# Attention and mixture of experts on one core: experts by chunk for both halves of the tokens, and gates sent through memory

## The chip, the cores and the metric

The kernel runs on one core of a Trainium2 chip. The metric is device microseconds (us) of one execution, the median of repeated runs. Engine names: PE is TensorE (matmul), PEld its weight loads, DVE is VectorE, ACT is ScalarE, POOL is GpSimd, SP is SyncE, whose queue issues nearly all transfers.

## The reference, cut to what matters

`x` is 1024 tokens of width 256. An attention block comes first, then the block that the change touches:

```
mod = silu(c) @ wmod                      # shifts, scales and gates for both blocks
x = x + ga * attention(layernorm(x) * (1 + ca) + sa)   # 16 heads of 128, window of 64 keys, rope,
                                                       # low-rank terms on q, k, v and output
h = layernorm(x) * (1 + cb) + sb
scores = softmax(h @ gate_w.T)            # 8 experts
w, idx = top_k(scores, 2);  w = w / sum(w)
y = sum over the two chosen experts e:  w_e * (silu(h @ w1[e]) * (h @ w3[e])) @ w2[e]   # 176 columns each
shared = (silu(h @ sw1) * (h @ sw3)) @ sw2                                              # 352 columns
x = x + gb * (y + shared)
```

The kernel computes all experts for all tokens and multiplies with a gate that is zero for the experts not chosen.

## The kernel before

All products in single precision are made from a high and a low part: for `a @ b` PE runs three matmuls (high by high, high by low, low by high). A part in high is a copy to a rounded type (ACT), a part in low a subtraction (POOL for weights, DVE for data).

There is no scheduler at run time. Each engine works down a list written out by hand: `PE_ORDER`, `ACT_ORDER`, `DVE_ORDER`, `POOL_ORDER`, `SP_ORDER`. An entry such as `O2.7` is step O, number 2, of pair 7 of heads; entries `.8` belong to the end. Semaphores order the engines among each other; a wait holds everything behind it in its list.

Attention goes over 8 pairs of heads. On PE: Q is a projection of q or k (six matmuls of 128x512), V of v, S the scores, T the transposes of the probabilities, O the product with v (O0 and O1, or O2 and O3, are the two heads of one half; the second of them waits for the first through `o_first`), W the output projection (four per pair, all through one bank `W_BANK`, so W waits until DVE has added the one before to `res`), G and P the low-rank terms. On ACT: E is the exponential, T the copy of the transposed probabilities to `probs_t`, O the division by the sum, X the high part of the head output; on DVE XL is its low part, which W needs.

The end comes in two halves of 512 tokens (n // 2 in Z steps). DVE: ZV the variance, ZN the normalisation; ACT: ZR the square root between them; PE: Z the transposes; ACT: ZK and ZH the scaled copies; DVE: ZL the low part. LG makes the logits on PE and subtracts the maximum on DVE, GX is the exponential on ACT, GA the choice of two experts (19 small DVE operations for each half), GI and GC lay the gates in high and low part into `g_cat`, GG transposes them on PE, GK copies them to `gate_t`.

The experts' inner columns and the shared ones lie in 14 chunks of 128 columns (`CH`), the first 3 (`SHARED`) without a gate. Before, unit n is chunk n % 14 of half n // 14: all 14 chunks for the first half of the tokens, then all again for the second, 28 units. A unit is FU on PE (12 matmuls of 128x512 and, in the 22 gated units, one more of 96x512 that spreads the gate of each column's expert over the partitions, L1140), SI on ACT (silu), FM on DVE (one product, or two in a gated unit: with the other projection, then with the gate, both read from PSUM banks), HI on ACT and FL on DVE (high and low part), FD on PE (12 matmuls of 128x256 that add up in two banks). UH and UL split the unit's first weights, DH and DL its second weights, each once per unit, so every chunk is loaded (LU, LN on SP) and split twice. FU of unit n waits for FM of unit n - 2, FD(n) is two FU later. After unit 13, Y and YA on DVE scale the first half and add the residual, Y on SP stores it; after unit 27 the second half follows.

Of the kernel before, what the change touches and what calls it, by code (L numbers as in the profile page):

```python
# [49 lines left out]

PE_ORDER = schedule("""
    Q0.0 Q1.0 G0.1 G1.1 V0.0 V1.0 Q2.0 Q3.0 Q4.0 Q5.0 Q6.0 Q7.0 Q0.1 G2.1 S0.0 Q1.1 Q2.1
    S1.0 V2.0 V3.0 P0.0 T0.0 V0.1 Q3.1 V1.1 T1.0 Q4.1 Q5.1 O0.0 Q6.1 P0.1 O1.0 S0.1 G0.2
    W0.0 G1.2 Q7.1 V2.1 T2.0 Q0.2 W1.0 G2.2 T3.0 Q1.2 O2.0 S1.1 O3.0 G0.3 V3.1 Q2.2 Q3.2
    T0.1 Q4.2 W2.0 Q5.2 T1.1 V0.2 P0.2 W3.0 G1.3 Q6.2 T2.1 Q7.2 G2.3 O0.1 S0.2 O1.1 Q0.3
    Q1.3 W0.1 Q2.3 T3.1 V1.2 Q3.3 O2.1 S1.2 O3.1 V2.2 T0.2 Q4.3 T1.2 V3.2 W1.1 G0.4 Q5.3
    V0.3 W2.1 G1.4 P0.3 O0.2 S0.3 O1.2 Q6.3 W3.1 V1.3 T2.2 Q7.3 W0.2 G2.4 Q0.4 T3.2 Q1.4
    V2.3 T0.3 O2.2 S1.3 O3.2 P0.4 G0.5 W1.2 Q2.4 Q3.4 W2.2 Q4.4 T1.3 Q5.4 W3.2 Q6.4 V3.3
    O0.3 S0.4 O1.3 G1.5 T2.3 V0.4 Q7.4 Q0.5 W0.3 T3.3 G2.5 Q1.5 O2.3 S1.4 O3.3 G0.6 Q2.5
    V1.4 W1.3 V2.4 Q3.5 T0.4 V3.4 Q4.5 Q5.5 W2.3 P0.5 T1.4 V0.5 W3.3 T2.4 G1.6 Q6.5 G2.6  # L60
    O0.4 S0.5 O1.4 Q7.5 Q0.6 W0.4 T3.4 V1.5 Q1.6 T0.5 Q2.6 Q3.6 O2.4 S1.5 O3.4 Q4.6 W1.4
    Q5.6 T1.5 Q6.6 O0.5 S0.6 O1.5 Q7.6 T2.5 V2.5 W2.4 G0.7 V3.5 G1.7 W3.4 T3.5 V0.6 Q0.7
    T0.6 W0.5 G2.7 Q1.7 P0.6 O2.5 S1.6 O3.5 V1.6 T1.6 W1.5 Q2.7 Q3.7 W2.5 T2.6 Q4.7 W3.5
    V2.6 V3.6 O0.6 S0.7 O1.6 P0.7 Q5.7 Q6.7 W0.6 Q7.7 T3.6 W1.6 V0.7 O2.6 T0.7 O3.6 S1.7
    V1.7 T1.7 W2.6 O0.7 W3.6 O1.7 V2.7 T2.7 V3.7 W0.7 T3.7 W1.7 O2.7 O3.7 W2.7 Z0.8 Z1.8
    W3.7 FU0.8 LG0.8 Z2.8 FU1.8 FU2.8 Z3.8 FD0.8 LG1.8 GG0.8 FD1.8 FU3.8 FD2.8 FU4.8 FU5.8 GG1.8 FD3.8
    FD4.8 FU6.8 FD5.8 FU7.8 FU8.8 FD6.8 FU9.8 FD7.8 FU10.8 FD8.8 FU11.8 FD9.8 FU12.8 FD10.8 FU13.8 FD11.8 FU14.8
# [17 lines left out]
    ZH1.8 ZR1.8 SI0.8 UH2.8 ZK2.8 ZH2.8 HI0.8 GX0.8 SI1.8 UH3.8 SI2.8 ZK3.8 ZH3.8 HI1.8 UH4.8 GI0.8 DH2.8
    GK0.8 GX1.8 HI2.8 DH3.8 SI3.8 UH5.8 DH4.8 GI1.8 HI3.8 SI4.8 UH6.8 HI4.8 SI5.8 GK1.8 UH7.8 DH5.8 HI5.8
    DH6.8 SI6.8 UH8.8 DH7.8 HI6.8 SI7.8 UH9.8 HI7.8 SI8.8 UH10.8 DH8.8 HI8.8 SI9.8 UH11.8 DH9.8 HI9.8 SI10.8
    UH12.8 DH10.8 HI10.8 SI11.8 UH13.8 DH11.8 HI11.8 SI12.8 UH14.8 DH12.8 HI12.8 SI13.8 UH15.8 DH13.8 HI13.8 SI14.8 UH16.8
    DH14.8 HI14.8 SI15.8 UH17.8 DH15.8 HI15.8 SI16.8 UH18.8 DH16.8 HI16.8 SI17.8 UH19.8 DH17.8 HI17.8 SI18.8 UH20.8 DH18.8
# [20 lines left out]
    FM1.8 GA2.8 ZL3.8 GC0.8 FL1.8 LG1.8 FM2.8 GA3.8 FL2.8 GA4.8 GA5.8 FM3.8 GC1.8 FL3.8 FM4.8 FL4.8 FM5.8  # L110
    FL5.8 FM6.8 FL6.8 FM7.8 FL7.8 FM8.8 FL8.8 FM9.8 FL9.8 FM10.8 FL10.8 FM11.8 FL11.8 FM12.8 FL12.8 FM13.8 FL13.8
    FM14.8 FL14.8 FM15.8 Y0.8 FL15.8 YA0.8 FM16.8 FL16.8 FM17.8 FL17.8 FM18.8 FL18.8 FM19.8 FL19.8 FM20.8 FL20.8 FM21.8
    FL21.8 FM22.8 FL22.8 FM23.8 FL23.8 FM24.8 FL24.8 FM25.8 FL25.8 FM26.8 FL26.8 FM27.8 FL27.8 Y1.8 YA1.8
# [1257 lines left out]
```

## Time and profile before

| | us |
|---|---|
| median of 3 runs | 460.47 (459.85 to 461.49) |
| the profiled execution | 460.7 |
| its span, first to last instruction | 458.9 |
| PE busy | 429.2 (94%) |
| DVE / ACT / POOL busy | 298.7 / 262.2 / 233.5 |

The profiled execution's time is 1.8 us above its span, and 0.2 us above the median. Busy time of PE counts pipelined matmuls whose ends overlap; the pace is seen from the distance of their starts.

### The profile page before, as it was taken

The numbers are of one execution on the slowest core, as the hardware profiler recorded it, in microseconds if no ns is written. First come the engines' busy times: TensorE is split into PE (matmuls) and PEld (weight loads), VectorE is DVE, ScalarE is ACT, GpSimd is POOL, SyncE is SP. The second block draws the span as 40 slices with busy tenths as digits, with TensorE's granted clock in tenths as the row PEclk, the third lists the DMA queues.
The fourth block names the chain that finished last, engine by engine and source line by source line (L and its number), as shares of the span: only waits on it lengthen the run. The fifth ranks groups of instructions, "written<-read, shape, count | busy, mean of one in ns | idle before, by whom it ended". The sixth has DMA issues, their size and how long they took to land.

```text
span 458.9 us, 9830 instructions
## 1 busy us (share of the span) xinstructions
PE 429.2 (94%) x3738; PEld 379.4 (83%) x3738; DVE 298.7 (65%) x540; ACT 262.2 (57%) x691; POOL 233.5 (51%) x176
## 2 busy tenths in 40 slices
...
GB/s 234 353 121 36 35 50 67 36 70 54 77 0 14 116 3 24 90 14 109 10 2 1 59 25 4 51 53 1 31 60 62 89 113 120 106 97 121 87 52 46
DMA packets 15902, 30.88 MB, mean 67 GB/s; under 512 B 2096, under 2 KB 8368, under 8 KB 15856
## 3 DMA queue, kind: packets, MB, share of 16 engines
...
q10 hardware_dynamic: 256, 0.39, 0.3%
q14 instruction: 16, 0.13, 0.1%
...
## 4 chain that ended last, share of the span: by engine, by line
PE 82%; DVE 10%; ACT 3%; issue 2%; DMA 2%; SPq 0%; DVEq 0%; ACTq 0%
PE bank L1014 52%; PE bank L1156 8%; PE bank L1213 7%; PE bank L1174 7%; PE bank L1186 3%; DMA lora_raw<-in_lora_pairs 2%; PE bank L1033 1%; PE bank L1140 1%; PE bank L1203 1%; DVE q_t L762 1%; DVE res L746 1%; PE bank L1044 1%; DVE rot L728 1%; DVE small L698 0%; PE bank L1115 0%
## 5 line engine op out<-in xcount | busy, mean ns | idle before, releaser
L1014 PE MATMUL bank<-hi_t,w_hi 128*128 128x512 f32 x240 | 97.9, 408 | 3.3 <-DVE lo_t L839 1.4
L1014 PE MATMUL bank<-lo_t,w_hi 128*128 128x512 f32 x240 | 94.8, 395 | 0.0
L1014 PE MATMUL bank<-hi_t,w_lo 128*128 128x512 f32 x240 | 94.6, 394 | 0.0
L480 POOL TENSOR_TENSOR w_lo<-w_raw,w_hi 128x640 fp32r<-128x640 f32 x28 | 44.0, 1572 | 68.3 <-ACT w_hi L642 68.3
L1014 PEld LDWEIGHTS bank<-hi_t,w_hi 128*128 128x128 f32 x240 | 45.8, 191 | 13.0 <-issue 5.2
L586 ACT ACTIVATE probs<-probs,neg_max 128x128 f32<-128x128 f32 x128 | 49.7, 393 | 11.6 <-DVE neg_max L925 11.5
L1014 PEld LDWEIGHTS bank<-hi_t,w_lo 128*128 128x128 f32 x240 | 45.5, 190 | 10.8
L1014 PEld LDWEIGHTS bank<-lo_t,w_hi 128*128 128x128 f32 x240 | 45.9, 191 | 7.2
L423 POOL TENSOR_TENSOR w_lo<-w_raw,w_hi 128x512 fp32r<-128x512 f32 x24 | 31.0, 1296 | 26.5 <-ACT w_hi L523 26.4
L485 POOL TENSOR_TENSOR wo_lo<-wo_raw,wo_hi 128x256 fp32r<-128x256 f32 x28 | 30.7, 1098 | 26.6 <-ACT wo_hi L649 26.6
L600 ACT ACTIVATE probs<-probs,row_inv 128x128 f32<-128x128 f32 x128 | 40.5, 391 | 5.6 <-DVE row_inv L932 5.2
L1213 PEld LDWEIGHTS bank<-probs_t,v_sb 64*128 64x128 f32 x320 | 38.0, 187 | 6.2 <-issue 3.8
L1213 PE MATMUL bank<-probs_t,v_sb 64*128 64x128 f32 (+1 forms) x320 | 42.4, 277 | 0.1
L654 ACT ACTIVATE rot<-bank 128x512 f32<-128x512 f32 x28 | 16.7, 598 | 41.3 <-PE bank L1140 35.9
L1014 PE MATMUL bank<-wo_hi,o_hi 128*128 128x256 f32 x128 | 37.1, 290 | 2.4 <-DVE o_lo L935 2.0
L447 POOL TENSOR_TENSOR q_t<-rot 128x512 f32<-128x512 f32 x16 | 20.6, 1285 | 36.9 <-issue 14.8
L1014 PE MATMUL bank<-w_hi,hi_t 128*128 128x256 f32 x128 | 37.7, 295 | 0.2
L595 ACT ACTIVATE probs_t<-bank 128x512 f32<-128x512 f32 x32 | 19.0, 593 | 32.1 <-PE bank L1213 17.3
L922 DVE TENSOR_TENSOR probs<-bank,mask_sb 128x512 f32<-128x512 f32 x32 | 22.0, 687 | 23.2 <-PE bank L1174 14.5
L1203 PE MATMUL bank<-probs_t,v_sb 64*128 64x128 f32 x256 | 37.0, 285 | 0.0
L1014 PE MATMUL bank<-wo_lo,o_hi 128*128 128x256 f32 x128 | 36.4, 284 | 0.0
L1014 PE MATMUL bank<-wo_hi,o_lo 128*128 128x256 f32 x128 | 36.4, 284 | 0.0
...
## 6 DMA issues: line engine op xcount, KB each, us to landing
...
w_raw<-in_w_qkv SPq DMA_DIRECT2D x8, 768.0 KB, 5.8
wo_raw<-in_w_down SPq DMA_DIRECT2D x28, 128.0 KB, 2.0
...
wo_raw<-in_w_o SPq DMA_DIRECT2D x8, 256.0 KB, 2.6
...
rot<-in_w_mod SPq DMA_DIRECT2D x2, 512.0 KB, 9.7
out_y<-v_sb SPq DMA_DIRECT2D x4, 256.0 KB, 2.3
```

Of the source, the lines that this page charges most:

```text
L423: pool.tensor_tensor(out=w_lo[:, p % 2, :, cols], in0=w_raw[:, p % 2, :, cols], in1=w_hi[:, p % 2, :, cols].bitcast(f32), op=ALU.subtract) \
L447: pool.tensor_tensor(out=place(first, slot), in0=by_half_block(rot[:, n % 2, 0]), in1=by_half_block(rot[:, n % 2, 3]), op=ALU.subtract).th ...
L480: pool.tensor_tensor(out=w_lo[:, 0, n % 2, 0:UPW], in0=raw_up(n), in1=w_hi[:, 0, n % 2, 0:UPW].bitcast(f32), op=ALU.subtract).then_inc(up_ ...
L485: pool.tensor_tensor(out=wo_lo[:, 0, n % 2], in0=raw_down(n), in1=wo_hi[:, 0, n % 2].bitcast(f32), op=ALU.subtract) \
L586: last = act.activation(probs[:, n % 2, b * 128:b * 128 + 128], probs[:, n % 2, b * 128:b * 128 + 128], ACT.Exp, bias=neg_max[:, n % 2, b: ...
L600: last = act.activation(view, view, ACT.Identity, scale=row_inv[:, n % 2, b:b + 1])
L922: dve.tensor_tensor(out=probs[:, n % 2], in0=S_BANK[n % 2][:, :], in1=mask_sb[:, n // 2], op=ALU.add).then_inc(masked, 1)
L1014: last = pe.matmul(dst, lhs(a, at), rhs(b, at), start=n == 1, stop=n == 3 * len(contraction), **more)
L1156: last = pe.matmul(dst, act_parts[a][:, n % 2, b * 128:b * 128 + 128], wo_parts[w][:, 0, n % 2], start=n % CH == a == w == b % 2 == 0, sto ...
L1174: last = pe.matmul(S_BANK[of][64 * c:64 * c + 64, b * 128:b * 128 + 128], q_t[rows, slot, part, q0:q0 + 64], seen_keys(rows, slot, part, 4 ...
L1203: return pe.matmul(O_BANK[h][:, cols], v_sb[0:64, slot, 4 * group + b, h * 128:h * 128 + 128], probs_t[0:64, h, cols], start=head == b == ...
L1213: return pe.matmul(O_BANK[h][:, cols], v_sb[64:128, slot, max(4 * group + j - 1, 0), h * 128:h * 128 + 128], probs_t[64:128, h, cols], sta ...
```

## The change

1. Units. A unit is now a chunk and a half: first the three shared chunks for the first half, then for the second, then each gated chunk for both halves in turn (`UNITS`). The outputs of the second half get banks 2 and 3 of their own. Weights lie in four slots (`SLOTS`), are loaded and split once per chunk, 14 times in place of 28; UH waits until both halves have used the slot. The high and low parts of the last 128 columns of `w_up` (the selector of L1140) are gone.
2. Gates. GX and GA run once, over the 64 columns of all tokens, after both halves' logits. GG transposes the gates to 8 rows of 512 in the bank of a unit that follows, GK copies them to `gates_sb` (8 partitions). DW on SP stores these 8 rows to memory (`gate_rows`) and waits for it; GD loads them back as `gate_tiles`, each row read once per partition that needs it: 11 tiles of 128 x 1024, 512 KB each, in a ring of four, in one or two transfers each. FM's second product reads that tile in place of a PSUM bank. L1140, GI, GC, ZM and `g_cat` are gone.
3. FM also waits for FL of unit n - 2, S0.0 for two operations on the gates of the residual, and DW, GD bring waits to SP.
4. ZW on ACT calls a square root early, before ZR0.0. In ACT's list ZR0 now stands ahead of X2.7 and X3.7, and GX, which now has the exponential of both halves, runs once.
5. Both outputs are scaled and stored at the end: Y0 YA0 Y1 YA1 follow the last FL.
6. All five lists are written anew, for attention too. In the attention of PE's list O0 and O1, O2 and O3 now stand next to each other, where another step stood between them in 15 of 16 cases (S in 12 of them), and the first four Q come first.

The end of PE's list before and after:

```diff
-    V1.7 T1.7 W2.6 O0.7 W3.6 O1.7 V2.7 T2.7 V3.7 W0.7 T3.7 W1.7 O2.7 O3.7 W2.7 Z0.8 Z1.8
-    W3.7 FU0.8 LG0.8 Z2.8 FU1.8 FU2.8 Z3.8 FD0.8 LG1.8 GG0.8 FD1.8 FU3.8 FD2.8 FU4.8 FU5.8 GG1.8 FD3.8
-    FD4.8 FU6.8 FD5.8 FU7.8 FU8.8 FD6.8 FU9.8 FD7.8 FU10.8 FD8.8 FU11.8 FD9.8 FU12.8 FD10.8 FU13.8 FD11.8 FU14.8
+    V1.7 T1.7 W2.6 O0.7 O1.7 W3.6 V2.7 V3.7 W0.7 T2.7 W1.7 T3.7 O2.7 O3.7 Z0.8 Z1.8 W2.7
+    W3.7 LG0.8 FU0.8 FU1.8 Z2.8 Z3.8 FU2.8 LG1.8 FD0.8 FU3.8 FU4.8 FD1.8 FU5.8 GG0.8 FD2.8 FD3.8 GG1.8
+    FD4.8 FU6.8 FU7.8 FD5.8 FU8.8 FD6.8 FU9.8 FD7.8 FU10.8 FD8.8 FU11.8 FD9.8 FU12.8 FD10.8 FU13.8 FD11.8 FU14.8
...
     FU23.8 FD21.8 FU24.8 FD22.8 FU25.8 FD23.8 FU26.8 FD24.8 FU27.8 FD25.8 FD26.8 FD27.8
```

ACT's new list at the end of attention and the start of the experts:

```diff
+    E2.7 E3.7 O2.7 O3.7 X0.7 X1.7 ZW0.8 V2.7 V3.7 UH3.8 T2.7 DH0.8 DH1.8 T3.7 ZR0.8 X2.7 X3.7
+    ZK0.8 ZK1.8 ZH0.8 ZH1.8 DH2.8 DH3.8 ZR1.8 SI0.8 SI1.8 ZK2.8 ZK3.8 ZH2.8 ZH3.8 HI0.8 SI2.8 HI1.8 GX0.8
+    HI2.8 SI3.8 SI4.8 HI3.8 SI5.8 UH4.8 GK0.8 HI4.8 HI5.8 DH4.8 GK1.8 SI6.8 UH5.8 SI7.8 DH5.8 HI6.8 HI7.8
+    SI8.8 UH6.8 HI8.8 SI9.8 DH6.8 HI9.8 SI10.8 UH7.8 HI10.8 SI11.8 DH7.8 HI11.8 SI12.8 UH8.8 HI12.8 SI13.8 DH8.8
```

Two parts of DVE's new list:

```diff
+    FM2.8 LG1.8 FL1.8 GA0.8 FL2.8 GA1.8 FM3.8 GA2.8 FM4.8 FL3.8 FM5.8 FL4.8 FL5.8 FM6.8 FM7.8 FL6.8 FL7.8
...
+    FM25.8 FL25.8 FM26.8 FL26.8 FM27.8 FL27.8 Y0.8 YA0.8 Y1.8 YA1.8
```

The new list of SP at the same place, and then the code:

```diff
+    LDW0.7 LDL0.8 LU2.8 LU1.8 LU0.8 LN1.8 LN0.8 LU3.8 LN3.8 LN2.8 LU4.8 LN4.8 LU5.8 LN5.8 DW0.8 GD0.8 GD1.8
+    GD2.8 GD3.8 LU6.8 LN6.8 LU7.8 LN7.8 GD4.8 LU8.8 LN8.8 GD5.8 LU9.8 LN9.8 GD6.8 LU10.8 LN10.8 GD7.8 LU11.8
...
+UNITS = ([(c, h) for h in range(2) for c in range(SHARED)]
+         + [(c, h) for c in range(SHARED, CH) for h in range(2)])
+LAST_OF = {c: u for u, (c, h) in enumerate(UNITS)}
...
+        gates_sb = lora_raw[0:E, :]
+        gate_tiles = (q_t[:, 1, 0, :], q_t[:, 1, 1, :], cos_sb[:, :], sin_sb[:, :])
...
+                if kind == "DW":
+                    sp.wait_ge(gates_kept, 2)
+                    sp.dma_start(gate_rows, gates_sb).then_inc(gates_out, 16)
+                    sp.wait_ge(gates_out, 16)
+                if kind == "GD":
...
+                        sp.wait_ge(act_done, LAST_OF[SHARED + n - 4] + 1)
+                    for e, lo, hi in gate_spans(n):
+                        sp.dma_start(gate_tiles[n % 4][lo:hi],
+                                     gate_rows[e:e + 1].broadcast_to([hi - lo, T])) \
+                            .then_inc(ld_gate[n % 4], 16)
...
-                if gated(n):
-                    pe.wait_ge(gates_kept, 2 if n >= 6 else 1)
-                    last = pe.matmul(bank[6 + n % 2][:, :], w_hi[0:96, 0, n % 2, 512:UPW],
-                                     gate_t[:, half], start=True, stop=True)
+                    if m and routed(u) in (1, 2):
+                        pe.wait_ge(gates_kept, routed(u))
...
+                        dve.wait_ge(mul_done, routed(n))
+                        dve.wait_ge(ld_gate[j % 4], gates_loaded(j))
                         dve.tensor_tensor(out=act_raw[:, n % 2], in0=up_gated[:, n % 2],
-                                          in1=bank[6 + n % 2][:, :], op=ALU.mult).then_inc(act_done, 1)
+                                          in1=gate_tiles[j % 4][:, at], op=ALU.mult) \
+                            .then_inc(act_done, 1)
...
+                    act.wait_ge(ld_up[n % SLOTS], n // SLOTS * 16 + 16)
...
+                        act.wait_ge(up_ready, LAST_OF[n - SLOTS] + 1)
...
-                    dve.wait_ge(down_done, CH * (n + 1))
+                    dve.wait_ge(down_done, 2 * CH - 1 + n)
```

## Rows read from the trace of the kernel before

**Rows 1.** The page's span, and busy time by engine.

```profile
span 458.9 us, 9830 instructions
PE 429.2 (94%) x3738; PEld 379.4 (83%) x3738; DVE 298.7 (65%) x540; ACT 262.2 (57%) x691; POOL 233.5 (51%) x176
```

**Rows 2.** Stretches: length, each engine's busy us, granted PE clock, DMA share, GB/s.

```profile
28.00:60.00 32.00, 29.79 (x250) 24.13 (x251) 26.95 (x41) 12.28 (x34) 19.30 (x14) 1.00 0.18 63
307.30:354.00 46.70, 40.20 (x253) 35.51 (x253) 34.99 (x100) 28.91 (x46) 11.90 (x9) 0.93 0.15 45
312.00:317.80 5.80, 5.49 (x32) 5.10 (x32) 2.16 (x6) 2.88 (x6) 0.00 (x0) 0.71 0.00 1
337.40:340.10 2.70, 2.70 (x13) 2.70 (x14) 1.69 (x7) 2.09 (x4) 0.00 (x0) 0.50 0.55 170
358.50:448.20 89.70, 89.70 (x500) 77.97 (x499) 44.14 (x63) 45.22 (x80) 55.22 (x41) 1.00 0.31 95
```

**Rows 3.** PE's waits from 307.3 to 354 us: total, times, longest; first two of seven.

```profile
PE bank L1014 <- DVE o_lo L935: 2.0, 1, 2.0
PE bank L1014 <- DVE lo_t L839: 1.4, 1, 1.4
```

**Rows 4.** Chain that ended last, in order of time: starts of FU, gated, then ungated units.

```profile
370.46 2.78 PE bank L1014 x12
...
374.91 2.78 PE bank L1014 x12
...
392.49 2.75 PE bank L1014 x12
...
396.67 2.75 PE bank L1014 x12
```

**Rows 5.** PE's timeline: O then S; O2.7 then O3.7; the first transposes Z0, Z1.

```profile
235.22 0.32 PE L1213 MATMUL bank<-probs_t,v_sb 64*128 64x64 f32 x1
...
236.48 1.98 PE L1174 MATMUL bank<-k_t,q_t 64*64 64x128 f32 x64
...
307.30 0.32 PE L1213 MATMUL bank<-probs_t,v_sb 64*128 64x64 f32 x1
...
308.69 0.37 PE L1203 MATMUL bank<-probs_t,v_sb 64*128 64x128 f32 x1
...
314.34 1.97 PE L1115 MATMUL bank<-id_sb,q_t 128*128 128x128 f32 x8 [0.29 <-DVE q_t L687]
```

**Rows 6.** ACT's timeline: copy T3.7, X2.7 and X3.7, the table and square root ZR0.

```profile
305.30 0.60 ACT L595 ACTIVATE probs_t<-bank 128x512 f32<-128x512 f32 x1 [0.67 <-PE bank L1186]
310.05 1.08 ACT L607 ACTIVATE o_hi<-bank 128x512 fp32r<-128x512 f32 x2 [4.15 <-PE bank L1213]
311.15 1.28 ACT L557 ACT_TABLE_LOAD   x1
312.45 0.20 ACT L557 ACTIVATE small<-small 128x4 f32<-128x4 f32 x1
```

**Rows 7.** DVE's timeline: the variance ahead of ZR0, a gate step, FL27, Y1, YA1.

```profile
309.99 0.17 DVE L677 TENSOR_SCALAR small<-small 128x4 f32<-128x4 f32 x1
...
328.06 0.19 DVE L883 TENSOR_REDUCE small<-small 128x4 f32<-128x32 f32 x1 [0.65 <-ACT small L625]
...
451.14 0.69 DVE L986 TENSOR_TENSOR w_lo<-rot,w_hi 128x512 fp32r<-128x512 f32 x1 [0.70 <-ACT w_hi L662]
453.68 1.29 DVE L993 TENSOR_TENSOR v_sb<-bank,mod_b 128x512 f32<-128x512 f32 x2 [1.85 <-PE bank L1156]
454.88 1.28 DVE L1001 TENSOR_TENSOR v_sb<-v_sb,res 128x512 f32<-128x512 f32 x2
```

**Rows 8.** DMA issues: count, KB of one, median us from issue to landing.

```profile
w_raw<-in_w_qkv SPq DMA_DIRECT2D x8, 768.0 KB, 5.8
wo_raw<-in_w_down SPq DMA_DIRECT2D x28, 128.0 KB, 2.0
...
out_y<-v_sb SPq DMA_DIRECT2D x4, 256.0 KB, 2.3
...
cos_sb<-in_cos_t SPq DMA_DIRECT2D x1, 512.0 KB, 9.9
```

More of the change, by code:

```diff
@@ L85 @@
[L85 to L89, printed above, removed]
@@ L110 @@
[L110 to L113, printed above, removed]
+    QA0.0 QA1.0 QA2.0 QA3.0 G0.1 R0.0 QA4.0 QA5.0 M0.0 M1.0 QA6.0 N0.0 QA7.0 N1.0 QA0.1 QA1.1 R1.0
@@ new lines @@
+    W1.7 ZV0.8 ZN0.8 XL2.7 XL3.7 W2.7 ZL0.8 ZL1.8 W3.7 ZV1.8 LG0.8 ZN1.8 FM0.8 FM1.8 ZL2.8 ZL3.8 FL0.8
+    FM2.8 LG1.8 FL1.8 GA0.8 FL2.8 GA1.8 FM3.8 GA2.8 FM4.8 FL3.8 FM5.8 FL4.8 FL5.8 FM6.8 FM7.8 FL6.8 FL7.8
+    FM8.8 FL8.8 FM9.8 FL9.8 FM10.8 FL10.8 FM11.8 FL11.8 FM12.8 FL12.8 FM13.8 FL13.8 FM14.8 FL14.8 FM15.8 FL15.8 FM16.8
+    FL16.8 FM17.8 FL17.8 FM18.8 FL18.8 FM19.8 FL19.8 FM20.8 FL20.8 FM21.8 FL21.8 FM22.8 FL22.8 FM23.8 FL23.8 FM24.8 FL24.8
+    FM25.8 FL25.8 FM26.8 FL26.8 FM27.8 FL27.8 Y0.8 YA0.8 Y1.8 YA1.8
@@ L321, in place, with up_banks, routed, gate_spans @@
                 "p u (b i) -> p u b i", b=4)
-        def raw_up(n):
-            return w_raw[:, n % 4 // 2, n % 2, 0:UPW]
-        def raw_down(n):
-            return wo_raw[:, n % 4 // 2, n % 2]
-        def up_banks(n):
-            return (bank[6], bank[7]) if n < 2 else (bank[2 + 2 * (n % 2)], bank[3 + 2 * (n % 2)])
-        def gated(n):
-            return n // CH * (CH - SHARED) + n % CH - SHARED + 1 if n % CH >= SHARED else 0
+        def up_banks(u):
+            return (bank[2], bank[3]) if u == 1 else (bank[6 - 2 * (u % 2)], bank[7 - 2 * (u % 2)])
+        def routed(u):
+            return max(u - 2 * SHARED + 1, 0)
+        def gate_spans(j):
+            of = [(j * 128 + i) // FI for i in range(128)]
+            return [(e, of.index(e), 128 - of[::-1].index(e)) for e in sorted(set(of))]
+        def gates_loaded(j):
+            return 16 * sum(len(gate_spans(i)) for i in range(j % 4, j + 1, 4))
         @block.sync
```

355 lines of the change are left out of this document (163 added, 192 removed).

## The prediction

> **What bounds the kernel now.** I read the page first: PE is busy 429.2 of 458.9 us, no other engine above 65% [rows 1]. That figure counts overlapping matmuls, so I went on to the stretches, to see where PE has gaps. From 358.5 to 448.2 us, the experts, PE is busy without a gap at full clock, while DVE, ACT and POOL work 44, 45 and 55 of 90 us, and the transfers take 0.31 of the DMA engines [rows 2]: there only what PE is given to do sets the time. The stretch between, from the end of W1.7 (307.3 us, where O2.7 starts [rows 5]) to the start of FU6 (354.0 us), is another thing: 46.7 us with 40.2 busy, so 6.5 us idle, and the granted clock averages 0.93 [rows 2]. The waits name the places, o_lo (W2.7 behind X and XL) and lo_t (FU0 behind ZL) first [rows 3]. From 28 to 60 us PE is idle for 2.2 us, and DVE works 27 of 32 us [rows 2]: the first rotations.
>
> **The change part by part.**
>
> *The gate matmul goes.* In the chain a gated unit takes 374.91 - 370.46 = 4.45 us from FU to FU, one without a gate 396.67 - 392.49 = 4.18 [rows 4]. All 22 go: 22 x 0.27 = 5.9 us off the path. The new GG transposes are as many as the old, so I price them alike.
>
> *Weights split once.* It halves work of ACT and POOL, both idle for a third of the stretch or more beside a PE without gaps [rows 2]. Worth nothing by itself. PE hides it, and with a unit at 4.18 us it still does: DVE's 44 us and ACT's 45 were for 90 us, and 5.9 us less leaves them about half idle.
>
> *The stretch 307.3 to 354.* Z0 starts 314.34 - 307.30 = 7.0 us after W1.7's end [rows 5]. Between, the variance is done at 309.99 + 0.17 = 310.16 [rows 7], ACT then finishes X2 and X3, loads the table and takes the root from 312.45 [rows 6]: 2.3 us in which nothing else is missing. ZW loads the table earlier, and ZR0 stands ahead of X2: Z0 comes 4.7 us after W1.7. In the new order PE has T3.7 (four transposes, about 0.5: a quarter of the 1.97 for eight after the clock had fallen [rows 5]), then waits about 0.65 for ACT's copy (0.60 [rows 6]), O2 and O3 need 1.39 + 1.26 = 2.65 [rows 5]; at 3.8 it waits 0.9 for Z0. W2 no longer waits for XL, which runs while Z0 and Z1 do, but W3, now right behind W2, waits for DVE's addition, about 0.8 (an operation of this shape takes 0.69 [rows 7] and a handover). LG0, FU1 and FU2 cover the chain of the second half, ZV1 to ZL3, which before had only LG0 and part of an FU in front. So 6.5 us of waits become about 2.4: 4.1 less. After its waits the clock had fallen: 0.71 over 5.8 us and 0.50 (the lower level, 1.2 GHz) over 2.7 [rows 2], together 0.29 x 5.8 + 0.5 x 2.7 = 3.0 us lost. Fewer waits, but not none: I take half of that back, 1.5. Sum 5.6 us; bounds nothing (the same waits elsewhere) and 9.5 (no waits, full clock).
>
> The rule on table loads: the row shows 1.28 us for the load, and the root starts 1.30 after the load does [rows 6]. The Trainium skill, "ScalarE: Activation LUTs", section "What ACT_TABLE_LOAD costs", gives 1283 ns and another 1380 ns for draining, 2.66 us in all, for every switch. By that the early ZW would be worth 1.4 us more and the sum 7.0 us; the trace has no such gap here, so the row stands.
>
> *The gates once.* 19 small DVE steps of at least 0.19 us [rows 7] now over 64 columns: 3.6 us, 7.2 if each took double. Cover: FU3, FU4, FD1, FU5, 3 x 2.75 [rows 4] and 1.4, some 9.7 us. Nothing. If that cover went, GG0 would hold PE by the difference.
>
> *Gates through memory.* New waits: SP stands at DW, behind it GD0 to GD3, LU6, LN6; DVE stands at FM6's second product, behind it FM7, FL6, and FU8 on PE, which needs FM6. From GG1: GK1 0.6 (as the T copy [rows 6]), DW 2.0 to 2.3 (the nearest store and the smallest row of 128 KB [rows 8]), GD0's 512 KB, then 0.69 for the product. Between 128 KB at 2.0 us and 768 KB at 5.8 [rows 8], 512 KB are 4.3 us. Sum 7.6 to 7.9 and handovers. PE has FD4, FU6, FU7, FD5 in that time: 2 x 1.43 (4.18 - 2.75 [rows 4]) + 2 x 2.75 = 8.4 us. It just fits; I put 0.5 us for it, bounds 0 and (at cos_sb's 9.9 us [rows 8]) 5.6. The product itself, from SBUF in place of a bank, takes what the SBUF row of its shape takes, 0.69 [rows 7]. The next cover is ACT's: UH6 waits for LU6, which is queued behind four tiles, 2 MB. At the stretch's rate (95 GB/s at a share of 0.31, so 306 GB/s busy [rows 2]) a tile takes 1.7 us; LU6 lands about 2.2 + 4 x 1.7 + 2.9 = 12 us after GK1, and UH6, HI8, SI9 and FM9 are wanted before FU11, which stands behind five FD and five FU, 5 x (1.43 + 2.75) = 20.9 us; less some 4 us for GK1 and those four, 17 us after GK1. Nothing, with 5 us to spare. Later tiles are asked for three pairs of units ahead.
>
> *O next to O.* O2.7 to O3.7, next to each other, are 308.69 - 307.30 = 1.39 us apart; O with S behind it gives way after 236.48 - 235.22 = 1.26 [rows 5]. The second head waits for the first. 0.13 us in 12 to 15 places: 1.6 to 2.0 us **lost**; I take 1.7.
>
> *Both outputs at the end.* FL27 ends at 451.83, Y1 starts at 453.68, 1.85 later [rows 7]. Now Y0 and YA0 run in that gap, two and two operations, 2.5 us from their rows: Y1 is 0.65 late. Their transfers, two more of 256 KB (2.3 us [rows 8]), are issued ahead of the last two; nothing.
>
> *Attention's new order, S0's wait.* PE's work is the same. S0.0 comes earlier and waits for DVE's gates of the residual; first QA and R0 share DVE, which is nearly full there. I take 0, bounds -2 (all idle time there gone) and +4.
>
> Sum: -5.9 - 5.6 + 0.5 + 1.7 + 0.65 = -8.65. From the profiled execution's 460.7 us that is 452.05; the median lies 0.2 lower, so **452 us**.
>
> **Rivals.**
>
> *A: the row read 128 times is slow* (slower than before). Every descriptor of a tile reads the same 4 KB. Nothing in the trace reads that way. Take t us per tile: UH6 is late from t = (17 - 2.2 - 2.9) / 4 = 3.0 us, and the loss is about 4 (t - 3.0), since ACT stands with SI9 behind it. It eats the whole gain at t = 5.2 (about 100 GB/s). The two bounds are 1.7 and cos_sb's 9.9, that one in a crowd; at the middle, 5.8, it costs 11 us: **463 us** (460 to 480). For it: only one place of memory serves all. Against: the busy rate of 306 GB/s leaves room. The Trainium skill, "DMA: Bandwidth & Descriptors", section "Latency and other measured facts", reports streams in step with each other, which it suspects of meeting in one memory channel, at 103 GB/s where others have 207; no run here shows it. An estimate from that figure is 5.1 us for a tile, no gain at all.
>
> *B: the stretch keeps its waits.* The chain W1, variance, root, Z0, ZK, ZH, ZL is as long as before but for the table; W3 behind W2 and FM behind the later silus take the place of what went. Then only the 2.3 us or less of the table come back, and the time is 460.5 - 8.65 + 3.9 = **456 us**, 458 if nothing does. For it: DVE is busy 35 of the 47 us [rows 2].
>
> *C: attention loses.* DVE, at 27 of 32 us [rows 2], hands out fill banks late when Q follows Q, and the two banks stall PE by up to 4 us: **456 us**.
>
> **How the numbers follow.** Forecast 0.57 (448.5 to 455.5), A 0.20, B 0.15, C 0.08. The range leaves out most of A above and a little below: 448.5 to 460. A change within 0.3% (1.4 us) can't be told from none. Forecast, B, C and a mild A are faster: 0.80; A where it eats just the gain is the same: 0.06; A beyond, 0.14.
>
> **What would show it.** Units 6 to 27 at 4.18 us from FU to FU; no L1140. Z0 less than 5.5 us after W1.7, PE idle under 4 us up to FU6, a clock below full for under 5 us. O to O 1.39 us in all pairs. GD landing in about 4.3 us, the first FM with a tile not behind it for long, UH6 ended before SI9 is wanted. Y1 about 2.5 us after FL27. Wrong it would be made by GD's time to landing (A), waits of W3, FU2 or FD0 on ACT and DVE (B), or waits on rot before 100 us (C).

## The result, and the profile after

The changed kernel takes **448.62 us** (median, 448.34 to 448.95) where the kernel before takes 460.18 beside it: a ratio of 0.9748, 95% interval 0.9727 to 0.9768. The forecast was 452, its range 448.5 to 460: the median lies 0.12 us inside its lower end, less than these runs differ by, so that it lies inside is luck. The profiled execution took 448.95 us. Its page, span and busy time by engine [rows 1]:

```profile
span 447.2 us, 9683 instructions
PE 420.5 (94%) x3716; PEld 372.6 (83%) x3716; DVE 299.6 (67%) x515; ACT 241.2 (54%) x659; POOL 188.7 (42%) x147
```

PE has 22 matmuls fewer, and its share is the same 94%: the page alone can't say where 11.7 us of span went. Stretches can (columns as in [rows 2]): from W1.7's end to just before FU6, and the experts.

```profile
307.68:345.50 37.82, 35.22 (x243) 30.91 (x242) 24.86 (x71) 20.07 (x33) 3.23 (x4) 1.00 0.05 15
345.50:437.00 91.50, 91.50 (x526) 80.67 (x525) 53.27 (x65) 34.89 (x64) 19.65 (x19) 1.00 0.36 99
```

The first stretch has 2.6 us of idle PE where before there were 6.5, and the granted clock is 1.00 where it was 0.93 [rows 2]. PE's waits in it, all of them (total, times, longest), against [rows 3]:

```profile
PE bank L1016 <- DVE res L945: 0.9, 1, 0.9
PE bank L1118 <- DVE q_t L706: 0.9, 1, 0.9
PE bank L1216 <- ACT probs_t L613: 0.7, 1, 0.7
```

These are W3, Z0 and O2, the three that the prediction left standing. PE's timeline has Z0 here, 4.87 us after W1.7 (7.0 before [rows 5]):

```profile
312.55 1.09 PE L1118 MATMUL bank<-id_sb,q_t 128*128 128x128 f32 x8 [0.88 <-DVE q_t L706]
```

Eight transposes take 1.09 us; the same eight took 1.97 [rows 5] at the lower clock. The chain that ended last, starts of FU in the experts (FU6, then units with a gate, FU27 at the end) [rows 4]:

```profile
346.99 5.47 PE bank L1016 x24
...
366.54 2.75 PE bank L1016 x12
...
370.72 2.75 PE bank L1016 x12
...
433.42 2.76 PE bank L1016 x12
```

370.72 - 366.54 = 4.18 us, as predicted, for every gated unit now. The end, on DVE's timeline: FL27, Y0, YA0, Y1 [rows 7]:

```profile
438.94 0.69 DVE L988 TENSOR_TENSOR w_lo<-rot,w_hi 128x512 fp32r<-128x512 f32 x1 [0.70 <-ACT w_hi L681]
439.55 1.28 DVE L995 TENSOR_TENSOR v_sb<-bank,mod_b 128x512 f32<-128x512 f32 x2
440.75 1.28 DVE L1003 TENSOR_TENSOR v_sb<-v_sb,res 128x512 f32<-128x512 f32 x2
441.95 1.28 DVE L995 TENSOR_TENSOR v_sb<-bank,mod_b 128x512 f32<-128x512 f32 x2
```

Y1 comes 441.95 - 439.63 = 2.3 us after FL27's end, 1.85 before [rows 7].

Set side by side, in us of span, with the terms as the prediction put them:

| term | predicted | traces |
|---|---|---|
| 22 gate matmuls | -5.9 | -5.9 (3 in the stretch, 18 from FU6 to FU27: 91.2 to 86.4, one behind) |
| stretch W1.7 to FU6, without its 3 gate matmuls | -5.6 | -7.0 (46.7 to 38.9, less 0.8) |
| gates through memory | +0.5 | 0 |
| O next to O, and attention's order | +1.7 and 0 | +0.8 (T3.7 and W1.7 both done at 308.1, before at 307.3; not clear of what two executions differ by, see the experiments) |
| outputs at the end | +0.65 | +0.4 |
| sum | -8.65 | -11.7 |

Gates through memory, on DVE's timeline: FM6's second product, the first that reads a gate tile, was the only one to wait for one.

```profile
352.92 0.69 DVE L983 TENSOR_TENSOR rot<-rot,q_t 128x512 f32<-128x512 f32 x1 [1.83 <-DMA q_t<-gate_rows]
```

It ended at about 353.6, and FU8, which waits for it, started at 353.88 behind FD5 by the chain (its first matmul at 353.76 on the timeline): 0.3 us or less to spare.

The other cover that the prediction named, ACT's, was drawn on too. On ACT's timeline UH6, the split of the weights that are loaded behind four gate tiles, waits for them:

```profile
360.49 0.63 ACT L659 ACTIVATE w_hi<-w_raw 128x512 fp32r<-128x512 f32 x1 [3.10 <-DMA w_raw<-in_w_up]
```

That is 13.9 us after GK1's end (346.63), where 12 was worked out. Behind it SI9 started 0.6 us after FU9 had ended, so UH6 did not end before SI9 was wanted. FM9 ended at 364.36, FU11 started at 366.54: some 2 us were left of the 5 that the prediction had to spare, and PE waited for nothing.

### The profile page after: what moved, and what is told of

Read it like the earlier page. It is cut to its first block, busy times and chain, and to the rows that moved or that the text cites. A ratio compares the mean times of both kernels' runs of the same rounds, so it can differ in the third digit from the quotient of the medians.

```text
span 447.2 us, 9683 instructions
## 1 busy us (share of the span) xinstructions
PE 420.5 (94%) x3716; PEld 372.6 (83%) x3716; DVE 299.6 (67%) x515; ACT 241.2 (54%) x659; POOL 188.7 (42%) x147
## 4 chain that ended last, share of the span: by engine, by line
PE 86%; DVE 7%; DMA 2%; POOL 1%; ACT 1%; issue 1%; SPq 0%; DVEq 0%; POOLq 0%
PE bank L1016 57%; PE bank L1157 8%; PE bank L1216 8%; PE bank L1177 6%; PE bank L1189 3%; DMA lora_raw<-in_lora_pairs 2%; PE bank L1036 1%; PE bank L1206 1%; DVE q_t L781 1%; PE bank L1264 1%; DVE res L765 1%; DVE v_sb L995 1%; PE bank L1047 1%; DVE rot L751 1%; POOL w_lo L444 0%
## 5 line engine op out<-in xcount | busy, mean ns | idle before, releaser
L498 POOL TENSOR_TENSOR w_lo<-w_raw,w_hi 128x512 fp32r<-128x512 f32 x14 | 18.1, 1293 | 72.7 <-ACT w_hi L659 72.7
L444 POOL TENSOR_TENSOR w_lo<-w_raw,w_hi 128x512 fp32r<-128x512 f32 x24 | 32.0, 1340 | 30.0 <-ACT w_hi L541 29.8
L681 ACT ACTIVATE w_hi<-rot 128x512 fp32r<-128x512 f32 x28 | 17.7, 633 | 34.9 <-DVE rot L983 32.3
L1016 PE MATMUL bank<-w_hi,lo_t 128*128 128x256 f32 x128 | 36.1, 282 | 0.0
L1016 PE MATMUL bank<-w_lo,hi_t 128*128 128x256 f32 x128 | 36.1, 282 | 0.0
L585 ACT ACTIVATE v_sb<-bank 128x512 f32<-128x512 f32 x32 | 18.9, 593 | 31.3 <-PE bank L1016 31.3
L468 POOL TENSOR_TENSOR q_t<-rot 128x512 f32<-128x512 f32 x16 | 21.6, 1347 | 32.0 <-DVE rot L747 15.3
```

Of the source, the lines that this page charges most:

```text
L444: pool.tensor_tensor(out=w_lo[:, p % 2, :, cols], in0=w_raw[:, p % 2, :, cols], in1=w_hi[:, p % 2, :, cols].bitcast(f32), op=ALU.subtract) \
L468: pool.tensor_tensor(out=place(first, slot), in0=by_half_block(rot[:, n % 2, 0]), in1=by_half_block(rot[:, n % 2, 3]), op=ALU.subtract).th ...
L498: pool.tensor_tensor(out=up_lo[:, n % SLOTS], in0=up_raw[:, n % SLOTS], in1=up_hi[:, n % SLOTS].bitcast(f32), op=ALU.subtract).then_inc(up ...
L585: act.activation(v_sb[:, slot, 2 * n:2 * n + 2].rearrange("p b d -> p (b d)"), of[0][:, :], ACT.Copy).then_inc(of[1], 1)
L681: act.activation(act_hi[:, n % 2], act_raw[:, n % 2], ACT.Copy) \
L1016: last = pe.matmul(dst, lhs(a, at), rhs(b, at), start=n == 1, stop=n == 3 * len(contraction), **more)
```

## The experiments

Differences are against 448.6 us; each run was timed beside the kernel before, at 460.6 to 460.9 us. Two executions differ before the part in question is reached: with the same lists up to there, T3.7 starts at 306.32 us in the trace of gates_late and at 308.02 in that of gate_matmul. So a difference of less than 1.7 us between two traces, counted from the start of the span, shows nothing by itself.

### What is the stretch's gain made of?

Theory: both the order of the steps and the early table are needed. Rivals: the one or the other alone.

**table_late**: ZW out, ZR0 behind X2 and X3 again.

```
-    E2.7 E3.7 O2.7 O3.7 X0.7 X1.7 ZW0.8 V2.7 V3.7 ... T3.7 ZR0.8 X2.7 X3.7
+    E2.7 E3.7 O2.7 O3.7 X0.7 X1.7 V2.7 V3.7 ... T3.7 X2.7 X3.7 ZR0.8
```

> From the changed kernel, ACT's early square root ZW is left out and ZR0 stands behind X2.7 and X3.7 again, so that the table is loaded between X3.7 and the root. If this chain sets Z0, Z0 comes 2.3 us later (1.28 us of table load and the rest of X2, X3), and PE idles about 3.2 us ahead of it in place of 0.9; the time rises by 2.3 us, and by 3 to 4 us if the longer idle time makes the granted clock fall, as in the kernel before. Rival: the two halves hide it, and the time rises by less than 1 us. By the page's 2.66 us for a switch it would be 3.7 us without any fall of the clock.

Measured: **453.39 us** (453.35 to 455.22), +4.8, where 2.3, or 3 to 4 with a fall of the clock, was expected; ratio 0.9860 (0.9832 to 0.9888). ACT's timeline, X, table and root:

```profile
311.22 1.09 ACT L625 ACTIVATE o_hi<-bank 128x512 fp32r<-128x512 f32 x2 [2.80 <-PE bank L1216]
312.32 1.28 ACT L575 ACT_TABLE_LOAD   x1
313.61 0.20 ACT L575 ACTIVATE small<-small 128x4 f32<-128x4 f32 x1
```

and Z0 on PE's timeline:

```profile
315.50 1.63 PE L1118 MATMUL bank<-id_sb,q_t 128*128 128x128 f32 x8 [4.32 <-DVE q_t L706]
```

Z0 waits 4.32 us in place of 0.88, 3.4 more and not the 2.3 expected: that was read from the order of before, where X started at 310.05, ahead of the variance's end at 310.16 [rows 6, 7]; here X starts at 311.22, 1.1 us behind the variance's end at 310.13 on DVE's timeline. The other 1.4 us is clock (0.83 from 310 to 320 us), the 1.63 us for transposes that take 1.09 at full clock being part of it. The load starts 0.01 us after X ends and the root 0.01 us after the load. The Trainium skill, "ScalarE: Activation LUTs", section "What ACT_TABLE_LOAD costs", adds 1380 ns for draining to its 1283; this trace agrees with the 1283 and has no room for the rest.

**order_back**: PE's order of eight steps as before, all else as after.

```
-    W3.7 LG0.8 FU0.8 FU1.8 Z2.8 Z3.8 FU2.8 LG1.8 FD0.8
+    W3.7 FU0.8 LG0.8 Z2.8 FU1.8 FU2.8 Z3.8 FD0.8 LG1.8
```

> The kernel after with one thing undone: TensorE's order of the fourteen steps behind W3.7 is that of the kernel before (FU0 LG0 Z2 FU1 FU2 Z3 FD0 LG1 in place of LG0 FU0 FU1 Z2 Z3 FU2 LG1 FD0); table load, ACT's list and DVE's list stay as after. Theory of the prediction (W1.7 to FU6 is won because the transposed blocks and logits come ahead of the products that need them): FD0 waits again for the chain Z3, ZK3, ZH2, ZH3, HI0, FL0 that stands between, 3 to 4.5 us, perhaps with part of the 1.5 us of clock, so 448.6 + 3 to 6 = 451.5 to 454.5. Rival (the early table load alone is what won the stretch, the order is worth nothing): within 1 us of 448.6.

Measured: **458.95 us** (456.00 to 462.06, 10 runs), +10.3; ratio 0.9957 (0.9935 to 0.9979). The direction is the theory's, the size is neither's. PE's waits from 300 to 345 us, those that are new or longer than in the kernel after:

```profile
PE bank L1157 <- issue: 3.6, 1, 3.6
PE bank L1118 <- DVE q_t L706: 2.9, 2, 2.0
...
PE bank L1016 <- issue: 0.7, 1, 0.7
```

and the stretches (the third column from the right is the clock):

```profile
320.00:330.00 10.00, 7.99 (x36) 6.77 (x35) 3.49 (x15) 2.08 (x3) 0.35 (x1) 0.69 0.00 0
330.00:340.00 10.00, 6.42 (x30) 5.51 (x29) 3.34 (x5) 6.19 (x9) 0.00 (x0) 0.84 0.01 2
340.00:350.00 10.00, 9.33 (x42) 7.91 (x42) 6.12 (x24) 2.66 (x4) 0.00 (x0) 0.78 0.00 0
```

The waits make 3.6 + 2.0 + 0.7 = 6.3 us more (FD0, Z2, FU3), the clock at most (0.31 + 0.16 + 0.22) x 10 = 6.9 (the idle time at the lower clock counted in): together 13.2, and the two spans differ by 460.3 - 447.2 = 13.1. This execution was the slowest of the ten (462.06 us), so the sum is its loss and not the median's 10.3. FD0's wait is put down to "issue"; ACT's timeline shows what it was. Z3 stands behind FU2, and in ACT's list ZK3, ZH2 and ZH3 stand ahead of HI0 (the last line), which FD0 needs:

```profile
334.15 0.78 ACT L629 ACTIVATE k_t<-bank,mod_c 128x512 f32<-128x512 f32 x1 [1.94 <-PE bank L1118]
334.83 1.44 ACT L636 ACTIVATE hi_t<-bank,mod_c 128x512 fp32r<-128x512 f32 x2
336.15 0.63 ACT L681 ACTIVATE w_hi<-rot 128x512 fp32r<-128x512 f32 x1
```

So PE's old order stands badly with the new lists of ACT and DVE. This prices the order within the new lists, not the order of before with its own.

**table_alone**: the kernel before with the early table and nothing else.

```
-    X0.7 X1.7 T2.7 V2.7 V3.7 DH0.8 DH1.8 T3.7 X2.7 X3.7 ZR0.8
+    X0.7 X1.7 ZW0.8 T2.7 V2.7 V3.7 DH0.8 DH1.8 T3.7 ZR0.8 X2.7 X3.7
```

> The kernel before with one part of the change alone: the square root's table is loaded early (ZW behind X1.7) and ZR0 stands ahead of X2.7 X3.7. TensorE's order is that of before, with W2.7 ahead of Z0. Theory (the early table pays only where the order lets it): the root comes about 2.3 us earlier, but X2.7 X3.7 stay about where they were, W2.7 waits for o_lo as before and holds Z0, so 0 to -1 us: 459.2 to 460.2. Rival (the table is worth its 2.3 us by itself, as the prediction counted it): 457.9 or less.

Measured: **460.36 us** beside 460.86; ratio 0.9990 (0.9977 to 1.0004). ACT does take the root at once:

```profile
308.90 0.20 ACT L557 ACTIVATE small<-small 128x4 f32<-128x4 f32 x1 [4.29 <-DVE small L679]
309.01 1.07 ACT L607 ACTIVATE o_hi<-bank 128x512 fp32r<-128x512 f32 x2
```

0.04 us after the variance, 2.3 before [rows 6, 7]. But W2.7 stands ahead of Z0 and waits for XL, which the root does not hasten:

```profile
310.96 0.39 PE L1016 MATMUL bank<-wo_hi,o_hi 128*128 128x256 f32 x1 [2.25 <-DVE o_lo L937]
313.31 1.80 PE L1117 MATMUL bank<-id_sb,q_t 128*128 128x128 f32 x8
```

Z0 has no wait of its own left, and nothing is won. The table is worth 4.8 us in the new order and at most 1 in the old. The new order without the table, table_late, keeps about 7.0 - 4.8 = 2.2 us of what the stretch won. So the two parts don't add: the table needs the new order, and the order gives most of its worth with the table.

### The 22 gate matmuls, and the splits

**gate_matmul**: the kernel after with one 96x512 matmul more in each gated unit, of no use, into a bank that FU then overwrites.

```
+                if routed(u):
+                    pe.matmul(up_banks(u)[0][:, :], up_hi[0:96, slot, 0:128],
+                              hi_t[0:96, 0, half * 512:half * 512 + 512], start=True, stop=True)
```

> From the changed kernel, each of the 22 gated units gets one more matmul of 96x512, of the shape of the gate matmul that went, ahead of the first projection into the same bank (overwritten by it; the output is the same). If a gate matmul costs its unit 0.27 us, as 4.45 against 4.18 us says, the time rises by 5.9 us; if only its own 0.23 us, by 5.0. Rival: PE has room and the gain came from the fewer splits: less than 2 us.

Measured: **453.67 us** (452.18 to 454.19), +5.05, ratio 0.9851 (0.9823 to 0.9879). The interval holds both figures, 5.0 and 5.9; the trace decides. The chain that ended last, starts of two FU that follow one another:

```profile
434.25 2.74 PE bank L1016 x12
...
438.66 2.75 PE bank L1016 x12
```

A unit takes 4.41 us here, 0.23 more than 4.18: the lower figure. The matmul put back is not quite the one that went, which stood behind FU's products and had a bank of its own (4.45 us a unit [rows 4]). The rival, less than 2 us, is out.

**split_twice**: chunks 4 to 13 are split twice, the second time into tiles that are free by then.

```
+                    if n >= SLOTS:
+                        act.activation((o_hi, o_lo)[n % 4 // 2][:, n % 2], up_raw[:, n % SLOTS], ACT.Copy)
...
+                    if n >= SLOTS:
+                        pool.tensor_tensor(out=v_sb[:, 1, n % 4], in0=down_raw[:, n % SLOTS],
+                                           in1=down_hi[:, n % SLOTS].bitcast(f32), op=ALU.subtract)
```

> From the changed kernel, the splits of the weights (ACT's two copies, POOL's two subtractions) of chunks 4 to 13 are each done twice, the second into scratch that nothing reads: about 10 x (0.63 + 0.41) us more on ACT and 10 x (1.29 + 1.1) us more on POOL. The units are set by PE, so the time stays within 0.5 us. Rival: splitting the weights once is what made the kernel faster, by less work on ACT and POOL: then 2 us or more come back.

Measured: **448.92 us** (447.68 to 449.87), +0.3, within the runs' spread. Over the experts, PE again has no gap while ACT and POOL work some 8 and 29 us more in them:

```profile
345.00:437.00 92.00, 92.00 (x529) 81.22 (x529) 53.86 (x65) 42.59 (x83) 48.47 (x39) 1.00 0.33 98
```

Splitting once is worth nothing in time here, as predicted. The second load of each chunk was not put back; that it was worth nothing either is argued only, from a PE without gaps beside it [rows 2].

### Gates through memory: rival A, and the cover

**gate_own_rows**: each tile is read from 128 different rows of `x`, so the kernel leaves the real gates out.

```
-                                     gate_rows[e:e + 1].broadcast_to([hi - lo, T])) \
+                                     x.rearrange("(p a) d -> p (a d)", a=4)[lo:hi]) \
```

> The kernel after, but each gate tile is loaded from 128 different rows of x of 4 KB, not 128 times from the one row of gates; the gates' values are replaced by this. Theory (the repeated read costs nothing measurable): the 512 KB tiles land 4.0 to 4.4 us after their issue as in the kernel after, FM6 waits 1.8 us as there, time 448.6 within 0.5. Rival (A row read 128 times is slow, but hidden by the cover): tiles land 0.5 us or more sooner, FM6's wait falls by as much, the time stays within 0.5 as TensorE did not wait in either.

Measured: **448.06 us** (447.38 to 448.84), -0.6, ratio 0.9731 (0.9708 to 0.9754), in which the kernel after lies. DMA issues of the kernel after, of the first tile and the last:

```profile
q_t<-gate_rows SPq DMA_DIRECT2D x1, 512.0 KB, 4.4
...
cos_sb<-gate_rows SPq DMA_DIRECT2D x1, 512.0 KB, 4.0
```

and of gate_own_rows:

```profile
q_t<-in_x SPq DMA_DIRECT2D x1, 512.0 KB, 3.5
...
cos_sb<-in_x SPq DMA_DIRECT2D x1, 512.0 KB, 3.2
```

These two tiles land 0.8 to 0.9 us sooner when they are read from 128 rows, and FM6 waits 0.91 us in place of 1.83; the cover hides it. So the theory, that the repeated read costs nothing measurable, fell, and its rival held. Behind the first tile, where transfers crowd, landing takes longer: for the fourth 9.0 us from its issue with the one row and 8.0 with 128. Between 350 and 360 us, where four tiles and the next weights come in, the DMA engines are 97% busy at 260 GB/s in the kernel after and 99% at 290 in this one. By these rates a tile of 512 KB takes 2.0 us of the stream against 1.8: rival A's mechanism exists, but is worth a tenth. The run changes two things, though, the repeat and the tensor: `x` lies in memory from the start, `gate_rows` was stored just before. Which of them costs the tenth was not separated. The Trainium skill, "DMA: Bandwidth & Descriptors", section "Latency and other measured facts", has 103 GB/s for copies whose rows lie 4 or 8 MiB apart, and only suspects streams in step behind it; nothing like that rate is seen here.

**gates_late**: SP loads the first tile twice, and waits in between.

```
+                    if n == 0:
+                        spans = gate_spans(0)
+                        for e, lo, hi in spans:
+                            sp.dma_start(gate_tiles[0][lo:hi],
+                                         gate_rows[e:e + 1].broadcast_to([hi - lo, T])) \
+                                .then_inc(twice, 16)
+                        sp.wait_ge(twice, 16 * len(spans))
```

> The kernel after, but the first gate tile is loaded twice: SP loads it, waits until it has landed, loads it again and only then goes on with the other tiles and with LU6. Everything behind DW on SP comes one landing, 4.4 us, later. Theory (the cover between GG1 and the first product with a tile is used up to 0.3 us): FM6's second product waits 1.8 + 4.4 = 6.2 us, FU8 about 4 us behind it; the lost time is not won back, as TensorE has no other gaps: 448.6 + 3.5 to 5 = 452.1 to 453.6. Rival (there is much more cover than the trace seems to say, or the later waits of UH6 decide): within 1 us of 448.6, or beyond 455.

Measured: **453.84 us** (453.73 to 454.45), +5.2, just above the 452.1 to 453.6 expected; ratio 0.9844 (0.9830 to 0.9857). SP goes on 3.7 us later, and the second load lands 0.5 us faster than the first tile did in the kernel after (3.9 against 4.4). DVE's timeline, FM6:

```profile
354.91 0.69 DVE L991 TENSOR_TENSOR rot<-rot,q_t 128x512 f32<-128x512 f32 x1 [5.19 <-DMA q_t<-gate_rows]
```

and PE's, FU8 and FU9:

```profile
355.75 0.77 PE L1024 MATMUL bank<-hi_t,w_hi 128*128 128x512 f32 x1 [3.23 <-DVE rot L991]
...
362.78 0.40 PE L1024 MATMUL bank<-hi_t,w_hi 128*128 128x512 f32 x1
```

FM6 waits 5.19 - 1.83 = 3.4 us more, and of these FU8 waits 3.2: the cover left was 0.1 to 0.2, and 0.3 or less by the first trace. Behind the wait PE's first matmul takes 0.77 us in place of 0.40, the clock is 0.75 from 350 to 360 us, and FU9 starts 362.78 - 355.75 = 7.03 us after FU8, in the kernel after 358.02 - 353.76 = 4.26: 2.8 us of clock on top of the wait, 6.0 in all. The spans differ by less, 4.7, as this execution had reached FU6 1.4 us sooner (345.46, there 346.82). UH6, in the same queue, still costs PE nothing.

### O next to O, and attention's order

**s_between**: in 15 of the 16 pairs (its expectation says 14), the next step (S in 10) goes between the two O, as before.

```
-    W1.1 Q0.3 Q1.3 T3.1 Q2.3 Q3.3 O2.1 O3.1 S1.2 T0.2
+    W1.1 Q0.3 Q1.3 T3.1 Q2.3 Q3.3 O2.1 S1.2 O3.1 T0.2
```

> From the changed kernel PE's list is altered in one way: in 14 of the 16 pairs of O the step that follows the pair (S in 10 of them) is put between its two heads. If the second head's wait for the first costs 0.13 us, as the distances 1.39 and 1.26 us say, the time falls by 10 to 14 x 0.13 = 1.3 to 1.8 us, to about 447. Rival: the wait is covered by other work or S delays the second head and what hangs on it: no change within 0.5 us, or slower.

Measured: **454.69 us** (454.16 to 455.90), +6.1, where -1.3 to -1.8 was expected: this fell. PE's timeline, S1.5 between O2.4 and O3.4:

```profile
226.83 0.32 PE L1216 MATMUL bank<-probs_t,v_sb 64*128 64x64 f32 x1
...
228.08 1.98 PE L1177 MATMUL bank<-k_t,q_t 64*64 64x128 f32 x64
...
229.99 0.32 PE L1216 MATMUL bank<-probs_t,v_sb 64*128 64x64 f32 x1
...
231.24 0.50 PE L1036 MATMUL bank<-lora_p,lora_c 96*128 96x256 f32 x2
...
234.01 0.36 PE L1016 MATMUL bank<-w_hi,hi_t 128*128 128x256 f32 x1 [0.89 <-DVE w_raw L726]
```

The three steps take 231.24 - 226.83 = 4.41 us, in the kernel after, side by side, 4.55. So the 0.14 is there, in this place. But both heads' rows are ready only with the second O, now 1.9 us later; X on ACT and XL on DVE wait for them, and in DVE's list the addition to `w_raw` for G0.7 stands behind XL. PE then waits for it, 0.89. DVE's waits from 60 to 310 us:

```profile
DVE o_lo L935 <- ACT o_hi L625: 39.0, 12, 6.5
```

In the kernel after it is 19.1 us in 10 waits. PE got six waits that the kernel after hasn't, 0.7 to 1.5 us each, 5.6 in all, for DVE, ACT or POOL. Less 15 x 0.14 = 2.1 for the swaps they make 3.5; the other 2.6 us of the loss were not traced to a place.

**s_lists**: S between in seven places, and the step that had been held goes ahead of XL or X in DVE's and ACT's lists.

```
-    O2.4 O3.4 S1.5 G0.7        (PE)          XL2.4 XL3.4 G0.7   (DVE)
+    O2.4 S1.5 O3.4 G0.7        (PE)          G0.7 XL2.4 XL3.4   (DVE)
```

> The kernel after with S put between the two O steps in 7 of the 10 places of s_between (S1.2, S0.3, S1.3, S0.4, S0.5, S1.5, S0.6), none of the other steps put there, and three lists adapted where s_between had a new wait behind such a place: DVE does G1.4 ahead of XL0.2 XL1.2 and G0.7 ahead of XL2.4 XL3.4, ACT does O1.3 ahead of X2.2 X3.2. Theory (the swap itself is worth 0.13 to 0.14 each; s_between lost because both heads' rows come 1.9 us later and DVE and ACT, in the order of their lists, hold back the step behind XL and X): the waits of 0.9, 1.5 and 0.9 us are gone, 448.6 - 1.0 = 447.6, at worst 448.6. Rival (S between the heads is itself slower, by TensorE or by contention): 450.5 or more, with waits in the same three places.

Measured: **447.99 us** (447.47 to 448.51), -0.6; ratio 0.9729 (0.9708 to 0.9751). The three waits are gone (one of 0.4 is left), and so is the loss: S between the heads loses nothing by itself, the rival fell. That the lists made the loss is shown for these three waits; the other three of s_between lay behind places that are not in s_lists, and no run has all 15 places with lists made for them in the new order. Whether the 0.6 is a gain the intervals can't tell; the traces say that it is none. PE's timeline, a step ahead of the first swap and then Z0, in s_lists:

```profile
58.71 0.50 PE L1016 MATMUL bank<-hi_t,w_hi 128*128 128x512 f32 x1 [0.46 <-POOL w_lo L444]
...
311.14 1.09 PE L1118 MATMUL bank<-id_sb,q_t 128*128 128x128 f32 x8 [0.88 <-DVE q_t L706]
```

and the same step in the kernel after, whose Z0 is at 312.55:

```profile
60.12 0.50 PE L1016 MATMUL bank<-hi_t,w_hi 128*128 128x512 f32 x1 [0.47 <-POOL w_lo L444]
```

From the one to the other it is 252.43 us in both. What the swaps win in their places (7 x 0.14 = 1.0) is given back on the way, 0.4 of it in the wait that is left.

**s_lists_tail**: two of the four last additions go to POOL besides.

```
+                if kind == "YB":
+                    pool.wait_ge(y_scaled, n + 1)
+                    pool.tensor_tensor(out=y_out[:, 2 * n:2 * n + 2], in0=y_out[:, 2 * n:2 * n + 2],
+                                       in1=res[:, 2 * n:2 * n + 2], op=ALU.add).then_inc(y_pool, 1)
```

> s_lists, and of the four additions at the end the second and third are done by POOL (1.35 us each, by the rows of its tensor_tensor on 128x512) while DVE goes on (0.60 each): DVE's last instruction ends 1.1 us earlier, POOL's 0.9 us earlier than DVE's last did; 0.9 us less than s_lists, about 446.7. Rival (POOL and DVE at once slow one another, or the outputs end with the transfer alone): no less than s_lists.

Measured: **448.28 us** (447.25 to 448.77): no gain seen; 0.9 us is near what such runs can tell. The trace shows what became of it. POOL's two additions, and DVE's last beside them:

```profile
440.78 2.86 POOL L498 TENSOR_TENSOR v_sb<-v_sb,res 128x512 f32<-128x512 f32 x2 [19.71 <-DVE v_sb L999]
442.68 1.52 DVE L1007 TENSOR_TENSOR v_sb<-v_sb,res 128x512 f32<-128x512 f32 x1
```

DVE's last addition takes 1.52 us where one takes 0.68 without POOL beside it, and ends 5.39 us after FL27's start against 5.48 there: 0.1 us sooner and not 1.1. That agrees with the rival, that POOL and DVE at once slow one another, but why the addition is longer no run tests.

**attention_before**: the old lists of all five engines for the attention, the new ones from there. One step of my joining was wrong: POOL's UL0.8, which waits for ACT, stood ahead of QB3.7.

> The kernel after with the lists of the kernel before for the attention: all five engines up to W0.7 (TensorE up to O1.7), with S and other steps between the two O steps, and with DVE's, ACT's, POOL's and SP's lists made for that; from there as after. Theory (O next to O costs 0.13 each where the other lists fit; the rest of the new order is worth about half of that): by the traces T3.7 ended 0.8 us later after the change than before, so 448.6 - 0.8 = 447.8. Rival (the new order is better and its O steps side by side are needed, as s_between seemed to say): 450 or more.

Measured: **454.40 us** (452.66 to 454.68), and the trace says why; PE's S1.7:

```profile
293.90 3.69 PE L1177 MATMUL bank<-k_t,q_t 64*64 64x128 f32 x64 [3.95 <-POOL k_t L471]
```

So this run tells nothing of the order.

**attention_mended**: the same with these two steps exchanged.

```
-    QB1.7 PG0.7 QB2.7 PL0.7 UL0.8 QB3.7 UL1.8
+    QB1.7 PG0.7 QB2.7 PL0.7 QB3.7 UL0.8 UL1.8
```

> attention_before with one step of POOL's list moved: UL0.8, which waits for ACT's UH0, stands behind QB3.7 and not ahead of it. In attention_before that step held QB3.7 and with it S1.7 (TensorE waited 4.0 us for k_t, then ran below full clock). Theory (the order of before for the attention costs nothing and its O steps apart are worth about 0.8): 447.8, S1.7 without that wait. Rival (the new order of the attention is worth some us, the seam was the lesser part of the loss): 450 or more with waits elsewhere.

Measured: **447.65 us** (447.35 to 448.51); ratio 0.9717 (0.9700 to 0.9735), -1.0. S1.7's wait is gone, and T3.7 on PE's timeline starts 0.7 us ahead of the kernel after, where it is at 307.68:

```profile
306.99 0.60 PE L1189 MATMUL bank<-id_sb,probs 128*128 128x128 f32 x4
```

So the new order of the attention is no gain. Whether it is a loss of a microsecond or nothing can't be told: the intervals of the two kernels overlap, and 0.7 us is less than T3.7 differs by between executions of the same lists. The run also shows that S between the heads does no harm where all lists are made for it.

## Why the prediction was right

**Direction and rivals.** Faster, as forecast, by 11.6 us where 8.65 was worked out. Rival A has its mechanism, at 0.8 to 0.9 us a tile; but at 260 GB/s a tile takes 2.0 us of the stream, below the 3.0 from which it was to cost something; of the 5 us that were to spare there, 2 were left. Rival B did not come: the early table and the order both work. Rival C did not come: up to 100 us PE waits 1.5 us for rotations where it was 2.1 before.

**Right as sized.** A unit at 4.18 us; Z0 4.87 after W1.7 (4.7 worked out), held by the chain from the variance over the root as it was to be; 2.5 us of waits in the stretch (2.4), the very three that were named; splits worth nothing. Put back in another place, 22 matmuls cost 5.05 us, 0.23 a unit, a little less than the 5.9.

**The clock, taken at half.** "Fewer waits, but not none: I take half of that back, 1.5." All 3.0 came back. In the kernel after, the waits of 0.9, 0.9 and 0.7 us left the clock at 1.00; one of 3.2 us (gates_late) was followed by a fall that cost 2.8 us more, one of 4.3 (table_late) by one that cost 1.4. That is the largest error, 1.5 of the 3 us between sum and result. All the errors that are left have the same sign, too little gain, and add up: with a bound 0.2 us higher the result would have lain outside.

**Memory, put at 0.5.** It was 0; the sum of 7.6 to 7.9 us against 8.4 was right (7.55 from GK1's start to FM6's end), and gates_late shows that it was as close as that, or closer.

**O next to O, +1.7, and the order, 0.** +0.8 together in the two profiled executions, which is not clear of what executions differ by; by attention_mended the new order is no gain, at most a loss of about 1 us. So the 1.7 was too much, or something else in the new order won part of it back; which, the runs don't show. The 0.14 per place is real (s_between's timeline), but seven places won nothing in all (s_lists). What the term left out: the place of a step also sets when everything behind it in other lists may go on. That was no error that the time shows, but it made s_between's forecast false by over 7 us.

**The end, +0.65.** +0.4.

**What stays open.** The order's own worth: order_back tried it against lists that were written for another, and so says that PE's order, ACT's and DVE's belong together, not what each is worth. Nor was any part of the attention's new order tried alone.
